# Relative attention on one core: where table products and head turns stand in a round, and near terms stored by groups of heads

## The chip, the cores and the metric

The kernel runs on one core of a Trainium2 chip. The time is device microseconds of one execution. Before the change the median of three runs is 849.56 us (848.85 to 850.91).

## The reference, cut to what matters

Six layers follow one another on 4 x 512 tokens of 128 channels, each added to its input. Only the second is touched, an attention of 16 heads of width 8 with relative positions: the score of query i and key j has, beside q·k, a term from the query and one from the key, both looked up by a bucket of the distance i - j.

```python
scores = jnp.einsum('bhqd,bhkd->bhqk', q, k) / scale
pos_k = (rel_embeddings @ Wk + bk).reshape(2 * ATT_SPAN, nH, d)
c2p_att = jnp.einsum('bhqd,hpd->bhqp', q, pos_k)
c2p = jnp.take_along_axis(c2p_att, c2p_pos, axis=-1)      # bucket of i - j
p2c_att = jnp.einsum('bhkd,hpd->bhkp', k, pos_k)
p2c = jnp.swapaxes(jnp.take_along_axis(p2c_att, p2c_pos, axis=-1), -1, -2)
probs = jax.nn.softmax(scores + (c2p + p2c) / scale, axis=-1)
ctx = jnp.einsum('bhqk,bhkd->bhqd', probs, v)
```

## The kernel before, in words

`relative_attend` (from L937) is one block in which every engine has its own program, written out in order, and waits for the others by semaphores.

**Tables.** For each of the 4 batches, 12 chunks of rows (c2p and p2c by bucket, and the plain q and k) are products of a weight with the normalised tokens (`row_products`, L1342 to L1346). ScalarE copies each chunk out with its bias (`copy_rows`, L1192 to L1200) into one of four row buffers, and SP stores it to DRAM (`store_chunk`, L1039 to L1049). The chunks of batches 0 and 1 (`EARLY` = 24) are computed ahead of the attention loop, the other 24 inside it, one in each of the quads 1 to 24, into the bank `ps_g`.

**Near terms.** Near the diagonal the bucket changes with the distance. For these 192 columns (`WIN`) a sum of both terms is built in the tile `near` from table rows that SP loads back: `near_part` (L1017 to L1031), on VectorE for batch 0 in two pieces of 32 query rows, on POOL for batches 1 to 3 in one piece of 64. `store_near` (L1154 to L1157) stores a piece over all 128 partitions, on POOL's queue, 48 KB to a partition for 64 rows. All stores count on one semaphore, `near_out`. A partition holds a head and a block of queries; 32 partitions are the four heads of a group. SP's `load_bias` (L1089 to L1094) loads from there, for one quad, two transfers of 64 partitions into `bias`, and for the first group of a batch it first waits for `near_out` (L1133, L1134). All other far distances have one bucket on each side and go through `store_far` and the stacked q and k.

**The loop.** 64 quads: 4 batches x 4 groups of heads x 4 blocks of 128 queries, in each of which the 4 heads of a group are handled together. The engines' programs meet in rounds. In round q:

- TensorE (L1419 to L1442): scores of quad q into four banks (L1384, it waits for VectorE's adds of quad q - 1); the heads of quad q - 3 turned (`turn_heads`, L1413 to L1417, into `ps_g`); the first two turns of quad q - 1 (L1396); the weighing of quad q - 2 by the values (L1409); the other two turns; then, in quads 1 to 24, a chunk's row product (L1346).
- VectorE (L1321 to L1329): copies of the last two turned quarters of quad q - 2 (L1294), four adds of the bias with a row minimum (L1307), the heads of quad q - 3 divided by their sums (`close_heads`, L1311 to L1319, a reciprocal at L1316 and a product at L1318). The first of these copies frees a turn bank for the first turn of the next round, the second for the second turn.
- ScalarE (L1234 to L1247): copies of the first two turned quarters of quad q - 1 (L1217), two exponentials, a copy of the heads into `headT` (L1231, one buffer), two exponentials (L1223), and then the row copy of the chunk.
- SP (L1118 to L1149): for a group of heads n and a block t the bias loads as soon as the quad four before is done, then a chunk's store, in a batch's first group the row loads of the next batch, in the second its far stores.

TensorE waits in L1425 for the row copy before it turns heads into the same bank:

```python
if 3 <= q:
    if EARLY <= cn < B * BATCH_CHUNKS:
        pe.wait_ge(rows_ready, cn + 1)
    turn_heads(q - 3)
```

Of the kernel before, what the change touches and what calls it, by code (L numbers as in the profile page):

```python
# [14 lines left out]
P = 128  # L15
# [40 lines left out]
WIN = 192  # L56
# [880 lines left out]
def relative_attend(nc, kept, name, x, xn, heads_out, consts, aside, dram):  # L937
# [4 lines left out]
    with ExitStack() as ctx:  # L942
# [15 lines left out]
        ROW_BUFS = 4  # L958
        EARLY = 2 * BATCH_CHUNKS

# [10 lines left out]
        probT = sb("probT", [P, 2, GROUP, T4, P])  # L971
        headT = sb("headT", [P, P])
        rate = sb("rate", [P, GROUP])
# [12 lines left out]
        rows_in, far_out = sem("rows_in"), sem("far_out")  # L986
        near_out = kept.enter_context(nc.semaphore(f"{name}_near_out"))
        near_steps, near_dve, near_pool = sem("near_steps"), sem("near_dve"), sem("near_pool")
# [17 lines left out]
        def chunk_side(m):  # L1006
            return m // (TABLE_CHUNKS + 1), m % (TABLE_CHUNKS + 1)

        def late_quad(cn):

            return cn - EARLY + 1

# [20 lines left out]
        with nc.Block() as block:  # L1033

            @block.sync
            def _(sp):
# [72 lines left out]
                for part in range(4):  # L1109
                    store_far(0, part)  # L1110
                for cn in range(2 * TABLE_CHUNKS, EARLY):
                    store_chunk(cn)
                    if cn == BATCH_CHUNKS + 5:
                        wait_stored(BATCH_CHUNKS)
                        sp.wait_ge(far_out, 64)
                        load_tiles(0)
                sp.wait_ge(filled, 1)

                for n in range(GROUPS_ALL):
# [9 lines left out]
                    for t in range(T4):  # L1129
                        if n:  # L1130

                            sp.wait_ge(neg_ready, 16 * (n - 1) + 4 * (t + 1))
                        if g == 0 and t == 0:  # L1133
                            sp.wait_ge(near_out, 16 * (len(NEAR_PIECES) + b))  # L1134
                        load_bias(n, t)
                        for cn in range(EARLY, B * BATCH_CHUNKS):
                            if n and late_quad(cn) == 4 * (n - 1) + t:
                                store_chunk(cn)
                        if g == 0 and b + 1 < B:

                            if t == 0:
                                wait_stored(BATCH_CHUNKS * (b + 1) + 2 * TABLE_CHUNKS)
                                if b == 0:
                                    sp.wait_ge(near_dve, len(NEAR_PIECES))
                                else:
                                    sp.wait_ge(near_pool, b)
                            for m in range(t, 2 * TABLE_CHUNKS, T4):
                                load_rows(b + 1, m)
                        if g == 1 and b + 1 < B:  # L1149
                            store_far(b + 1, t)  # L1150

            @block.gpsimd
            def _(pool):
                def store_near(b, q0, q1):  # L1154
                    n = (q1 - q0) // 8
                    dst = bass.AP(dram["near"].tensor, b * (P * 64 * WIN) + q0 * WIN, [(64 * WIN, P), (8 * WIN, n), (1, 8 * WIN)])
                    pool.dma_start(dst, view(near, q0 * WIN, (8 * WIN, n), (1, 8 * WIN))).then_inc(near_out, 16)  # L1157

# [14 lines left out]
                for b in range(1, B):  # L1173
                    pool.wait_ge(rows_in, 16 * ROW_LOADS * (b + 1))

                    pool.wait_ge(near_out, 16 * (len(NEAR_PIECES) + b - 1))
                    near_part(pool, 0, 64, between).then_inc(near_pool, 1)
                    pool.wait_ge(near_pool, b)
                    store_near(b, 0, 64)
                pool.wait_ge(near_out, 16 * (len(NEAR_PIECES) + B - 1))  # L1180

            @block.scalar
            def _(act):
# [42 lines left out]
                def copy_heads(q):  # L1226
                    act.wait_ge(weighed, q + 1)
                    if q:

                        act.wait_ge(heads_turned, q)  # L1230
                    nc.scalar.copy(headT[:, :], ps_c[:, 0:P]).then_inc(headT_ready, 1)  # L1231

                for q in range(QUADS + 3):
                    if 1 <= q <= QUADS:  # L1234
                        copy_turned(4 * (q - 1))
# [6 lines left out]
                    if q < QUADS:  # L1242
                        exp(4 * q + 2)
                        exp(4 * q + 3)
                    cn = EARLY + q - 1
                    if EARLY <= cn < B * BATCH_CHUNKS:
                        copy_rows(cn, ps_g[:, :])  # L1247

# [83 lines left out]
            def _(pe):  # L1332
# [80 lines left out]
                def turn_heads(q):  # L1413
                    pe.wait_ge(headT_ready, q + 1)
                    if q:
                        pe.wait_ge(heads_ready, q)
                    pe.transpose(ps_g[:, 0:P], headT[:, :], ident[:, :]).then_inc(heads_turned, 1)  # L1417
# [931 lines left out]
```

## Time and profile before

| | |
|---|---|
| median of 3 runs | 849.56 us (848.85 to 850.91) |
| the profiled execution, its own time | 848.5 us |
| its span, first to last instruction | 846.8 us |
| mean granted TensorE clock | 0.822 of full speed |
| TensorE matmul busy | 605.1 us (71%) |
| VectorE busy | 556.7 us (66%) |
| ScalarE busy | 430.8 us (51%) |
| POOL busy | 221.6 us (26%) |
| first score matmul, last closing of heads | 161.8 us, 499.0 us |

In the profile's rows PE is TensorE's matmuls, DVE VectorE, ACT ScalarE, and SPq the DMA queue of SyncE. A row of a timeline gives start, duration, engine, line, operation, output and inputs; "x8" are eight of them merged, and what stands in square brackets is the engine's idle time before and what ended it. An engine that is not the bottleneck may idle at no cost. A tile's prefix `l0am_` is the attention's name.

### The profile page before, as it was taken

How to read it: one execution, taken by the hardware profiler on the slowest of the kernel's cores; microseconds unless marked ns; L12 is line 12 of the kernel's file. 1: busy time of each engine (PE TensorE's matmuls, PEld its weight loads, DVE VectorE, ACT ScalarE, POOL GpSimd, SP SyncE). 2: the span in 40 equal slices, each digit the busy share in tenths (PEclk: the TensorE clock that was granted, in tenths of full speed). 3: DMA queues.
4: the chain of work that ended last, by engine and by line, in shares of the span. 5: the costliest groups of instructions: out<-in, count | busy, mean ns of one | idle time of the engine just before them, and what ended most of it. 6: DMA issues, size and time to landing. Idle time of an engine off the chain costs nothing. (4 is left out here: it accounts for less than half of the span.)

```text
span 846.8 us, 16700 instructions
## 1 busy us (share of the span) xinstructions
PE 605.1 (71%) x5246; PEld 429.6 (51%) x5246; DVE 556.7 (66%) x1957; ACT 430.8 (51%) x916; POOL 221.6 (26%) x267
## 2 busy tenths in 40 slices
PE   4588928419999997999799962509945743774781
PEld 3377915105665665666566642408943541442470
DVE  7511253817777776999699937832248999454897
ACT  2133514318887886888688841204524433643532
POOL 1743420003900670085000016273432002002000
PEclk9979958759999998999999986558986555997655
DMA  8579428999799969977945200865530000000001
GB/s 253 164 240 328 132 59 251 354 269 273 212 368 269 283 211 330 227 205 271 246 124 141 58 13 0 237 162 160 176 103 0 1 0 1 1 0 1 0 1 50
DMA packets 132134, 130.75 MB, mean 154 GB/s; under 512 B 29152, under 2 KB 109040, under 8 KB 131408
## 3 DMA queue, kind: packets, MB, share of 16 engines
q1 hardware_dynamic: 126208, 97.27, 41.7%
q0 software_dynamic: 3728, 31.36, 9.5%
q10 hardware_dynamic: 2112, 1.05, 0.5%
q8 instruction: 45, 0.74, 0.4%
q14 instruction: 41, 0.34, 0.1%
HBM read 73.38 MB, written 52.88 MB: 149 GB/s over the span
## 5 line engine op out<-in xcount | busy, mean ns | idle before, releaser
L1307 DVE CUSTOM_DVE_ANT_0 l0am_prob<-l0am_ps_s,l0am_bias 128x512 f32<-128x512 f32 x256 | 161.9, 688 | 64.6 <-PE l0am_ps_s L1384 35.5
L1223 ACT ACTIVATE l0am_prob<-l0am_prob,l0am_neg_top 128x512 f32<-128x512 f32 x256 | 172.1, 729 | 26.9 <-DVE l0am_neg_top L1307 26.7
L1396 PE MATMUL l0am_ps_t<-c_ident,l0am_prob 128*128 128x128 f32 x1024 | 140.0, 281 | 0.0
L1396 PEld LDWEIGHTS l0am_ps_t<-c_ident,l0am_prob 128*128 128x128 f32 x1024 | 115.5, 144 | 16.8 <-issue 16.4
L1384 PE MATMUL l0am_ps_s<-l0am_ks,l0am_qs 32*128 32x512 f32 x512 | 75.2, 657 | 35.9 <-DVE l0am_neg_top L1307 28.9
L1217 ACT COPY l0am_probT<-l0am_ps_t 128x512 f32<-128x512 f32 x128 | 69.2, 589 | 53.4 <-PE l0am_ps_t L1396 53.4
L1294 DVE COPY l0am_probT<-l0am_ps_t 128x512 f32<-128x512 f32 x128 | 82.0, 682 | 3.7 <-PE l0am_ps_t L1396 3.7
L691 DVE COPY l0f_xsT<-l0f_psT 128x128 f32<-128x128 f32 x46 | 13.4, 292 | 102.7 <-PE l0f_psT L775 102.7
L566 ACT ACTIVATE l0f_h<-l0f_psU,l0f_experts 128x128 f32<-128x128 f32 x184 | 52.6, 368 | 47.2 <-PE l0f_psU L785 46.1
L1409 PE MATMUL l0am_ps_c<-l0am_probT,l0am_v 128*9 128x128 f32 x2048 | 68.6, 275 | 0.9 <-issue 0.9
L1021 POOL TENSOR_TENSOR l0am_near<-l0am_rows_q,l0am_rows_k 128x352 f32<-128x352 f32 (+7 forms) x24 | 31.3, 1337 | 134.1 <-DMA l0am_rows_k<-position_k 134.1
L518 POOL DMA_INDIRECT token_results<-l0f_ys,l0f_token_i x46 | 43.9, 955 | 63.8 <-DVE l0f_ys L701 63.2
L785 PE MATMUL l0f_psU<-l0f_xsT,l0f_mine 128*128 128x128 f32 x368 | 54.7, 295 | 4.6 <-ACT l0f_h L566 1.9
L1409 PEld LDWEIGHTS l0am_ps_c<-l0am_probT,l0am_v 128*9 128x9 f32 x2048 | 49.8, 91 | 12.4 <-issue 11.3
L1027 POOL TENSOR_TENSOR l0am_near<-l0am_rows_q,l0am_rows_k 128x192 f32<-128x192 f32 (+6 forms) x96 | 54.0, 612 | 0.2
L785 PEld LDWEIGHTS l0f_psU<-l0f_xsT,l0f_mine 128*128 128x128 f32 x368 | 47.9, 203 | 8.7 <-issue 5.3
L1384 PEld LDWEIGHTS l0am_ps_s<-l0am_ks,l0am_qs 32*128 32x128 f32 x512 | 20.4, 186 | 62.8 <-DVE l0am_neg_top L1307 30.8
L508 POOL DMA_INDIRECT sorted_tokens<-l0f_xn,l0f_pos_i x32 | 31.3, 979 | 38.3 <-DVE l0f_pos_i L630 29.2
L1492 POOL TENSOR_TENSOR l0af_xn_shifted<-l0a_xn,l0af_bo 128x512 f32<-128x512 f32 x4 | 4.9, 1259 | 112.9 <-DMA l0af_ln_bias<-in_L_attn_ln_bias 112.9
L1417 PEld LDWEIGHTS l0am_ps_g<-c_ident,l0am_headT 128*128 128x128 f32 x64 | 9.1, 142 | 49.5 <-issue 29.9
L725 PE MATMUL l0f_psT<-c_ident,l0f_xn 128*128 128x128 f32 x32 | 9.5, 451 | 29.9 <-DVE l0f_xn L595 29.9
L775 PE MATMUL l0f_psT<-c_ident,l0f_xs 128*128 128x128 f32 x46 | 13.9, 302 | 23.6 <-DMA l0f_xs<-sorted_tokens 23.4
(307 smaller groups left out, 1068.7 us busy)
## 6 DMA issues: line engine op xcount, KB each, us to landing
l0am_bias<-near_terms SPq DMA_DIRECT2D x128, 192.0 KB, 4.4
near_terms<-l0am_near POOLq DMA_DIRECT2D x3, 6144.0 KB, 20.7
l0f_mine<-l0f_experts SPq DMA_DIRECT2D x46, 256.0 KB, 3.0
l0am_rows_k<-position_k SPq DMA_DIRECT2D x16, 448.0 KB, 6.6
near_terms<-l0am_near POOLq DMA_DIRECT2D x2, 3072.0 KB, 10.9
position_q<-l0am_rows SPq DMA_DIRECT2D x20, 224.0 KB, 4.1
l0am_rows_q<-position_q SPq DMA_DIRECT2D x20, 224.0 KB, 4.8
position_k<-l0am_rows SPq DMA_DIRECT2D x20, 224.0 KB, 3.8
```

The lines of the kernel that those rows point to most:

```text
L508: pool.indirect_dma_start(xs_dram[:, :], bass.IndirectOffsetOnAxis(ap=pos_i[:, t:t + 1], axis=0), xn[:, t, 0:XS_COLS], None).then_inc(scat ...
L518: pool.indirect_dma_start(ys_dram[:, :], bass.IndirectOffsetOnAxis(ap=token_i[:, s:s + 1], axis=0), ys[:, s % UNROLL, :], None).then_inc(y ...
L566: last = nc.scalar.activation(h[:, j, k, :], psU[:, s % 2, k, :], ACT.Gelu_apprx_tanh, bias=part_of(row, SLAB_B1 + k, 1))
L785: last = pe.matmul(psU[:, s % 2, k, :], mine[:, j, k * P:(k + 1) * P], xsT[:, j, :], start=True, stop=True)
L1027: last = engine.tensor_tensor(view(near, q0 * WIN + at, (WIN + 1, q1 - q0), (1, width)), view(rows_q, ROW_OF[pq] * 64 + q0, (1, q1 - q0), ...
L1217: nc.scalar.copy(probT[:, u // GROUP % 2, u % GROUP, :, :], ps_t[:, u % 2, :, :]).then_inc(copied_act, 1)
L1223: nc.scalar.activation(prob[:, k, :], prob[:, k, :], ACT.Exp, bias=neg_top[:, k:k + 1], scale=-1.0)\
L1294: dve.tensor_copy(probT[:, u // GROUP % 2, u % GROUP, :, :], ps_t[:, u % 2, :, :]).then_inc(copied_dve, 1)
L1307: dve.tensor_tensor_reduce(out=prob[:, k, :], in0=ps_s[:, j, :], in1=bias[:, j, at:at + S], scale=-1.0, scalar=HUGE, op0=ALU.add, op1=ALU.min,
L1384: pe.matmul(ps_s[:, j, :], qs[r, n % 2, t * P:t * P + P], ks[r, n % 2, :], start=True, stop=True, tile_position=(32 * j, 0)).then_inc(scor ...
L1396: last = pe.transpose(ps_t[:, u % 2, i, :], prob[:, u % SLOTS_, i * P:(i + 1) * P], ident[:, :])
L1409: last = pe.matmul(ps_c[32 * j:32 * j + DH + 1, 0:P], v[:, T4 * b + i, GROUP * g + j, :], probT[:, q % 2, j, i, :], start=(i == 0), stop=( ...
```

## The change

Four edits, all in `relative_attend`.

1. `EARLY` becomes 28: four more chunks are computed ahead of the loop; SP stores them between the bias loads of the first group. The other 20 stand in the quads 1, 2, 4, 5, 7, 8, ... 28, 29 (`LATE`), two in every three.
2. In those quads TensorE computes the product directly behind the scores, and ScalarE copies it at the head of its round.
3. The heads are turned at the end of TensorE's round, behind all turns; `headT` has two buffers. VectorE's program is unchanged.
4. `store_near` issues one DMA for each group of 32 partitions, each with its own semaphore; POOL builds and stores batches 1 to 3 in two pieces of 32 rows as well; SP waits, at the first block of each group of heads, for that group's semaphore alone.

```diff
-        EARLY = 2 * BATCH_CHUNKS
+        EARLY = 2 * BATCH_CHUNKS + 4
+        LATE = {1 + 3 * (cn - EARLY) // 2: cn for cn in range(EARLY, B * BATCH_CHUNKS)}
...
-        headT = sb("headT", [P, P])
+        headT = sb("headT", [P, 2, P])
...
-        near_out = kept.enter_context(nc.semaphore(f"{name}_near_out"))
+        near_out = [kept.enter_context(nc.semaphore(f"{name}_near_out{g}")) for g in range(GROUPS)]
...
-                        if g == 0 and t == 0:
-                            sp.wait_ge(near_out, 16 * (len(NEAR_PIECES) + b))
+                        if t == 0:
+                            sp.wait_ge(near_out[g], 16 * len(NEAR_PIECES) * (b + 1))
                         load_bias(n, t)
-                        for cn in range(EARLY, B * BATCH_CHUNKS):
-                            if n and late_quad(cn) == 4 * (n - 1) + t:
-                                store_chunk(cn)
+                        if n == 0:
+                            store_chunk(2 * BATCH_CHUNKS + t)
+                        elif 4 * (n - 1) + t in LATE:
+                            store_chunk(LATE[4 * (n - 1) + t])
...
                 def store_near(b, q0, q1):
-                    n = (q1 - q0) // 8
-                    dst = bass.AP(dram["near"].tensor, b * (P * 64 * WIN) + q0 * WIN, [(64 * WIN, P), (8 * WIN, n), (1, 8 * WIN)])
-                    pool.dma_start(dst, view(near, q0 * WIN, (8 * WIN, n), (1, 8 * WIN))).then_inc(near_out, 16)
+                    n, rows_, part = (q1 - q0) // 8, P // GROUPS, 64 * WIN
+                    for g in range(GROUPS):
+                        dst = bass.AP(dram["near"].tensor, (b * P + g * rows_) * part + q0 * WIN,
+                                      [(part, rows_), (8 * WIN, n), (1, 8 * WIN)])
+                        src = bass.AP(near[:, :].tensor, g * rows_ * part + q0 * WIN, [(part, rows_), (8 * WIN, n), (1, 8 * WIN)])
+                        pool.dma_start(dst, src).then_inc(near_out[g], 16)
...
-                    near_part(pool, 0, 64, between).then_inc(near_pool, 1)
-                    pool.wait_ge(near_pool, b)
-                    store_near(b, 0, 64)
+                    for k, (q0, q1) in enumerate(NEAR_PIECES):
+                        near_part(pool, q0, q1, between).then_inc(near_pool, 1)
+                        pool.wait_ge(near_pool, len(NEAR_PIECES) * (b - 1) + k + 1)
+                        store_near(b, q0, q1)
...
                 for q in range(QUADS + 3):
+                    if q in LATE:
+                        copy_rows(LATE[q], ps_g[:, :])
                     if 1 <= q <= QUADS:
                         copy_turned(4 * (q - 1))
...
-                    cn = EARLY + q - 1
-                    if EARLY <= cn < B * BATCH_CHUNKS:
-                        copy_rows(cn, ps_g[:, :])
...
                     if q < QUADS:
                         score(q)
-                    cn = EARLY + q - 2
-                    if 3 <= q:
-                        if EARLY <= cn < B * BATCH_CHUNKS:
-                            pe.wait_ge(rows_ready, cn + 1)
-                        turn_heads(q - 3)
+                    if q in LATE:
+                        cn = LATE[q]
+                        pe.wait_ge(rows_ready, cn)
+                        if q >= 4:
+                            pe.wait_ge(heads_ready, q - 3)
+                        row_products(cn, ps_g[:, :])
...
                         turn(4 * (q - 1) + 2)
                         turn(4 * (q - 1) + 3)
-                    cn = EARLY + q - 1
-                    if EARLY <= cn < B * BATCH_CHUNKS:
-                        if cn == EARLY + 1:
-                            pe.wait_ge(rows_ready, cn)
-                        if 3 <= q:
-                            pe.wait_ge(heads_ready, q - 2)
-                        row_products(cn, ps_g[:, :])
+                    if 3 <= q:
+                        if q in LATE:
+                            pe.wait_ge(rows_ready, LATE[q] + 1)
+                        turn_heads(q - 3)
```

## Rows read from the trace of the kernel before

**Rows 1.** Engines by stretch, 338 to 390 us (busy times, granted clock, DMA share, GB/s).

```profile
338.00:390.00 52.00, 52.00 (x698) 35.53 (x695) 49.34 (x146) 45.23 (x87) 27.02 (x39) 1.00 0.89 203
```

**Rows 2.** Timeline of TensorE, a round with a product (start us, duration us).

```profile
225.98 1.14 PE L1384 MATMUL l0am_ps_s<-l0am_ks,l0am_qs 32*128 32x512 f32 x8
...
230.16 1.02 PE L1346 MATMUL l0am_ps_g<-l0am_xnT,l0w_wext 128*112 128x512 f32 x2
231.11 1.14 PE L1384 MATMUL l0am_ps_s<-l0am_ks,l0am_qs 32*128 32x512 f32 x8
```

**Rows 3.** Timeline of TensorE, a plain round.

```profile
351.15 1.14 PE L1384 MATMUL l0am_ps_s<-l0am_ks,l0am_qs 32*128 32x512 f32 x8
352.22 0.33 PE L1417 MATMUL l0am_ps_g<-c_ident,l0am_headT 128*128 128x128 f32 x1
352.39 1.04 PE L1396 MATMUL l0am_ps_t<-c_ident,l0am_prob 128*128 128x128 f32 x8
353.35 1.06 PE L1409 MATMUL l0am_ps_c<-l0am_probT,l0am_v 128*9 128x128 f32 x32
354.35 1.09 PE L1396 MATMUL l0am_ps_t<-c_ident,l0am_prob 128*128 128x128 f32 x8
355.37 1.14 PE L1384 MATMUL l0am_ps_s<-l0am_ks,l0am_qs 32*128 32x512 f32 x8
```

**Rows 4.** Timeline of VectorE, the same round.

```profile
352.31 0.69 DVE L1307 CUSTOM_DVE_ANT_0 l0am_prob<-l0am_ps_s,l0am_bias 128x512 f32<-128x512 f32 x1 [0.17 <-PE l0am_ps_s L1384]
...
354.76 0.18 DVE L1316 RECIPROCAL l0am_rate<-l0am_ps_g 128x4 f32<-128x4 f32 x1
...
355.08 1.28 DVE L1294 COPY l0am_probT<-l0am_ps_t 128x512 f32<-128x512 f32 x2
```

**Rows 5.** Timeline of all engines at the loop's end.

```profile
498.14 0.27 ACT L1231 COPY l0am_headT<-l0am_ps_c 128x128 f32<-128x128 f32 x1 [2.80 <-PE l0am_ps_c L1409]
...
498.46 0.33 PE L1417 MATMUL l0am_ps_g<-c_ident,l0am_headT 128*128 128x128 f32 x1 [0.38 <-ACT l0am_headT L1231]
498.82 0.18 DVE L1316 RECIPROCAL l0am_rate<-l0am_ps_g 128x4 f32<-128x4 f32 x1 [1.59 <-PE l0am_ps_g L1417]
```

**Rows 6.** Timeline of TensorE, the scores after its two long stalls and the next.

```profile
331.94 2.09 PE L1384 MATMUL l0am_ps_s<-l0am_ks,l0am_qs 32*128 32x512 f32 x8 [4.88 <-DMA l0am_ks<-stacked_k]
...
338.49 1.14 PE L1384 MATMUL l0am_ps_s<-l0am_ks,l0am_qs 32*128 32x512 f32 x8
...
414.73 1.43 PE L1384 MATMUL l0am_ps_s<-l0am_ks,l0am_qs 32*128 32x512 f32 x8 [4.43 <-DVE l0am_neg_top L1307]
...
420.52 1.14 PE L1384 MATMUL l0am_ps_s<-l0am_ks,l0am_qs 32*128 32x512 f32 x8
```

**Rows 7.** Timeline of POOL, the two stores of batch 0 and batch 2's work.

```profile
160.05 0.60 POOL L1157 DMA_DIRECT2D near_terms<-l0am_near  x1 [32.62 <-DVE l0am_near L1027]
169.54 0.56 POOL L1157 DMA_DIRECT2D near_terms<-l0am_near  x1 [8.89 <-DVE l0am_near L1027]
...
282.83 10.44 POOL L1021 TENSOR_TENSOR l0am_near<-l0am_rows_q,l0am_rows_k 128x352 f32<-128x352 f32 x8 [49.99 <-DMA l0am_rows_k<-position_k]
...
311.63 0.56 POOL L1157 DMA_DIRECT2D near_terms<-l0am_near  x1 [0.30 <-POOL l0am_near L1027]
```

**Rows 8.** Timeline of all engines where the first bias is loaded and used.

```profile
179.82 1.31 SPq L1094 DMA_DIRECT2D l0am_bias<-near_terms  x2
...
184.60 0.69 DVE L1307 CUSTOM_DVE_ANT_0 l0am_prob<-l0am_ps_s,l0am_bias 128x512 f32<-128x512 f32 x1 [15.37 <-DMA l0am_bias<-near_terms]
```

**Rows 9.** DMA from 394 to 405 us, inside batch 3's store (queues; issues with KB, us to landing).

```profile
DMA packets 160, 4.73 MB, mean 430 GB/s; under 512 B 0, under 2 KB 64, under 8 KB 64
...
q0 software_dynamic: 95, 4.67, 100.2%
...
l0am_bias<-near_terms SPq DMA_DIRECT2D x5, 192.0 KB, 15.0
```

**Rows 10.** DMA from 409.5 to 413 us, the backlog of bias loads behind that store.

```profile
DMA packets 1075, 0.81 MB, mean 231 GB/s; under 512 B 66, under 2 KB 1066, under 8 KB 1073
```

More of the change, by code:

```diff
@@ L1007, in chunk_side @@
             return m // (TABLE_CHUNKS + 1), m % (TABLE_CHUNKS + 1)
-        def late_quad(cn):
-            return cn - EARLY + 1
         def view(what, offset, *dims):
@@ L1110, in _ @@
                     store_far(0, part)
-                for cn in range(2 * TABLE_CHUNKS, EARLY):
+                for cn in range(2 * TABLE_CHUNKS, 2 * BATCH_CHUNKS):
                     store_chunk(cn)
@@ L1145, in _ @@
                                 else:
-                                    sp.wait_ge(near_pool, b)
+                                    sp.wait_ge(near_pool, len(NEAR_PIECES) * b)
                             for m in range(t, 2 * TABLE_CHUNKS, T4):
@@ L1154, in store_near, with wait_near_stored @@
                 def store_near(b, q0, q1):
-                    n = (q1 - q0) // 8
-                    dst = bass.AP(dram["near"].tensor, b * (P * 64 * WIN) + q0 * WIN, [(64 * WIN, P), (8 * WIN, n), (1, 8 * WIN)])
-                    pool.dma_start(dst, view(near, q0 * WIN, (8 * WIN, n), (1, 8 * WIN))).then_inc(near_out, 16)
+                    n, rows_, part = (q1 - q0) // 8, P // GROUPS, 64 * WIN
[4 more added lines that the diff above has]
+                        pool.dma_start(dst, src).then_inc(near_out[g], 16)
+                def wait_near_stored(batches):
+                    for g in range(GROUPS):
+                        pool.wait_ge(near_out[g], 16 * len(NEAR_PIECES) * batches)
                 pool.wait_ge(xn_ready, T4)
@@ L1174, in _ @@
                     pool.wait_ge(rows_in, 16 * ROW_LOADS * (b + 1))
-                    pool.wait_ge(near_out, 16 * (len(NEAR_PIECES) + b - 1))
-                    near_part(pool, 0, 64, between).then_inc(near_pool, 1)
-                    pool.wait_ge(near_pool, b)
-                    store_near(b, 0, 64)
-                pool.wait_ge(near_out, 16 * (len(NEAR_PIECES) + B - 1))
+                    wait_near_stored(b)
+                    for k, (q0, q1) in enumerate(NEAR_PIECES):
+                        near_part(pool, q0, q1, between).then_inc(near_pool, 1)
+                        pool.wait_ge(near_pool, len(NEAR_PIECES) * (b - 1) + k + 1)
+                        store_near(b, q0, q1)
+                wait_near_stored(B)
             @block.scalar
@@ L1227, in copy_heads @@
                     act.wait_ge(weighed, q + 1)
-                    if q:
-                        act.wait_ge(heads_turned, q)
-                    nc.scalar.copy(headT[:, :], ps_c[:, 0:P]).then_inc(headT_ready, 1)
+                    if q >= 2:
+                        act.wait_ge(heads_turned, q - 1)
+                    nc.scalar.copy(headT[:, q % 2, :], ps_c[:, 0:P]).then_inc(headT_ready, 1)
                 for q in range(QUADS + 3):
+                    if q in LATE:
+                        copy_rows(LATE[q], ps_g[:, :])
                     if 1 <= q <= QUADS:
@@ L1416, in turn_heads @@
                         pe.wait_ge(heads_ready, q)
-                    pe.transpose(ps_g[:, 0:P], headT[:, :], ident[:, :]).then_inc(heads_turned, 1)
+                    pe.transpose(ps_g[:, 0:P], headT[:, q % 2, :], ident[:, :]).then_inc(heads_turned, 1)
                 for q in range(QUADS + 3):
```

## Prediction

> **What bounds the kernel now.** I read the page's share table and 40 slices first, then the attention loop by stretches, then one round of it engine by engine, then its waits. The page's chain of what ended last is no help here: it ends in the last layer. The loop is a series of rounds, one for each quad of heads, and a round's length is the distance between two starts of the score matmuls. From 338 to 390 us TensorE is busy all the time at a granted clock of 1.00, its upper level, 2.4 GHz [rows 1]. So a round there is TensorE's own sequence. It comes in two kinds. A plain round takes 4.22 us: scores 1.07, heads 0.17, two turns 0.96, weigh 1.00, two turns 1.02 [rows 3]. A round that also computes a table chunk takes 5.13 us: the product occupies 0.95 from its start to the next scores [rows 2]. Before there are 24 of these (quads 1 to 24) and 38 plain ones between the starts of quad 1 and quad 63. VectorE is nearly as full: it waits 0.17 us in a plain round and no more [rows 4]. So a wait of more than a few tenths put on VectorE must come out on TensorE.
>
> The second thing to see is the stalls. TensorE idles 4.88 us for a transfer of keys and 4.43 us behind a late bias; after each the round runs slowly, 6.55 and 5.79 us from start to start, 2.33 and 1.57 above 4.22 [rows 6]. Each lies inside a 6,144 KB store of near terms issued by POOL at the end of its work on a batch [rows 7]. In such a store the POOL queue moves 4.67 MB in 11 us, some 425 GB/s, and bias loads take 15.0 us to land [rows 9]. At the loop's start VectorE waits 15.37 us for the first bias, which SP may load only when all of batch 0's near terms are stored [rows 8].
>
> **The change part by part.** The sum is made against the profiled execution, 848.5 us (span 846.8 and 1.7 around it), which is 1.1 below the median of 849.56.
>
> *Four chunks computed ahead of the loop.* They leave four rounds: 4 x (5.13 - 4.22) = -3.6 us [rows 2, 3]. Their products, copies and waits for free row buffers lie in the 15.37 us in which VectorE waits for the bias [rows 8]; without that cover they cost at least four rounds' worth, 3.6. Their four stores go onto SP's queue between the bias loads of the first group, one issue each; I count them with the start below.
>
> *Products behind the scores, spread over quads 1 to 29.* TensorE's work is the same; 20 rounds keep a product. The heads' weight load no longer follows a row copy, but nothing between 5.13 and 5.17 (the parts of [rows 3] plus 0.95) says which; I take +0.03 x 20 = +0.6. ScalarE's copy of the rows moves to the head of its round. It has 6.8 us of idle in the 52 of [rows 1], and in a product round the product gives it 0.95 more, about what the copy needs.
>
> *Heads turned at a round's end.* VectorE's program is not changed: after its four bias adds it closes the heads of three quads ago, then copies the last two turned quarters, then adds again. Before, the heads were turned right after the scores, long before VectorE came to them. Now it waits. From the start of the heads matmul to the reciprocal is 0.36 us (498.46 to 498.82) [rows 5]; from the reciprocal to the copies 0.32; the two copies take 1.28 [rows 4]; a semaphore to the next engine about 0.05 (498.14 + 0.27 to 498.46) [rows 5]. The second turn of the next round needs the second copy, so it starts 0.36 + 0.32 + 1.28 + 0.05 = 2.01 us after the heads. From there TensorE has one turn (0.48), the weigh (1.00), two turns (1.02) to the next heads: 4.51 us in all, against 4.22. A plain round gets 0.29 us longer. In a product round the product fills that wait, so it costs nothing. Plain rounds with a closed head before them: quads 6 to 27 by threes (8) and 30 to 62 (33), 41 in all: 41 x 0.29 = +11.9 us. The adds then end 1.96 + 2.45 + about 0.1 = 4.51 after the heads, ahead of the next scores at 4.51 + 0.17, so no second wait is added. After the last scores the same delay comes once with nothing to hide it: 0.3 to 1.3, I take +1.
>
> *Near terms stored by groups of 32 partitions.* No row shows a store of 32 partitions. The two nearest are the present store over 128 partitions at 425 GB/s [rows 9] and a backlog of bias loads, each over 64 partitions, that keeps the queues full and still moves 231 GB/s [rows 10]. A group's store has fewer partitions than either and lies beyond the second, so I take 231, and keep 425 as the other end. Of the second end I am not sure: its packets are small, and small packets could be the reason. A 3,072 KB piece then takes 13.6 us (7.4 at the other end).
>
> The Trainium skill speaks against this edit (SBUF — State Buffer, Door 1: The DMA port swizzle): a transfer over partitions 0 to 31 reaches 8 of 16 ports and tends to 218 GB/s. The trace agrees as far as 231 against 425 goes; by 218 a piece would take 14.4 us and the total would come out some 4 us above mine.
>
> Start: the first piece is issued at 160.05, and both have landed when SP loads the bias at 179.82 [rows 7, 8]; of these 19.8 us 14.8 are 6.29 MB at 425 and 5.0 the rest. With 27.2 in place of 14.8 the store ends near 192.3. Group 0's last part is through about 10 us earlier, but the bias load it releases starves behind the other groups, as the 15.0 us landings show [rows 9]. First add at about 192.1 instead of 184.6: +7.5. At 425 group 0 is free near 174, its load gets through as the rest ends, near 180.4: -4.2. Once group 0 waits for less, what is late next is SP's order: the table stores and row loads ahead of the second bias.
>
> Stalls: each later batch now has two bursts instead of one, about 18 us apart (half of POOL's 28.8 us, 282.83 to 311.63, plus more instructions; POOL idles 50 us before, so doubling it would do no harm) [rows 7]. A bias load is issued at the end of one quad's adds and needed by those four quads later: 3 x 4.22 + 1.76 = 14.4 us before, 3 x 4.51 + 2.05 = 15.6 with the longer rounds. A burst shrinks from 14.8 to 13.6. So a stall of 4.43 shrinks by 2.4 to about 2.0. Three of the bursts meet plain rounds: 6. Removed are 4.88 + 4.43 + 2.33 + 1.57 = 13.2. Whether a stall of 2 brings a slow round no row shows; I take none (bounds 0 and 3 x 2.33). Net -7.2. At 425 a burst takes 7.4 and nothing remains: -13.2.
>
> Sum: -3.6 + 0.6 + 11.9 + 1.0 + 7.5 - 7.2 = +10.2 on 848.5, or about 860 against the median.
>
> **The rivals.** *A. The group stores run at full rate* (other end of the row bounds). The sum is -3.6 + 0.6 + 11.9 + 1.0 - 4.2 - 13.2 = -7.5: 842. For it: the present store shows that one queue reaches 425 with packets of a partition each, and a group keeps such packets, half as long [rows 9]. Against it: the 231 of [rows 10]. It decides where a piece takes less than about 10 us. Chance 0.38. A rule of the Trainium skill would bring this about (DMA: Bandwidth & Descriptors, The descriptor swizzle): an engine is picked from the partition, partitions 0 to 63 on engines 0 to 7 and the rest on 8 to 15, so that groups 0 and 2 would run side by side and a piece would take no longer than now; no run here shows it for 32 rows.
>
> *B. The heads' wait costs nothing*, while stores are slow: if the turns did not have to wait for VectorE's second copy, 11.9 and 1.0 go: -2.7, 847. For it, only that 0.17 us of slack and some overlap could take part of the 0.29 [rows 4]; against it, the order on VectorE is fixed. Chance 0.07, half of it below 847.
>
> *C. The stores are slow and every burst stalls the loop as one did before* (+7 more): 867. Chance 0.08, held in the range's upper part.
>
> **How the numbers follow.** Forecast 0.47, A 0.38, B 0.07, C 0.08. The point is the likeliest case, 860, whose own range is 852 to 868 (start 0 to +10, stalls -13 to 0). The range reaches to A: 838 to 868. About 0.3% (2.5 us) is what a measurement of this kernel can tell from no change. A gives faster in most of its chance; its slow edge, B and the forecast's fast edge give 0.12 for no change; slower is 0.48, faster 0.40.
>
> **What would show it.** Right: plain rounds of 4.5 us from scores to scores, with the turns waiting for VectorE's copies and VectorE's reciprocal waiting for the heads; product rounds of 5.1 to 5.2, 20 of them, ending at quad 29; a near piece that takes 13 us or more; first add after 190 us. Wrong: plain rounds still at 4.22 (then B); near pieces done in 8 us and the first add near 180 (then A); a loop that stalls for 4 us or more in a burst (then C); any wait of ScalarE's row copy that delays a turn, which I have at nothing.

## The result, and the profile after

| | before | after |
|---|---|---|
| median of 10 runs each, same chip | 849.24 us | 890.65 us (886.52 to 896.58) |
| ratio, 95% interval | | 1.0495 [1.0461, 1.0529] |
| profiled execution, span | 848.5, 846.8 us | 887.6, 885.9 us |
| mean granted TensorE clock | 0.822 | 0.826 |

The change makes the kernel 41 us slower. The direction forecast was right; the size, +10, was not, and the time lies outside the range. The spans differ by 39.1 us. I split them at the starts of the score matmuls of the 64 quads:

| part of the span | before | after | difference | forecast |
|---|---|---|---|---|
| to the scores of quad 1 | 187.18 | 202.39 | +15.2 | +7.5 |
| 62 rounds at their undisturbed lengths | 283.2 | 292.9 | +9.7 | +8.9 |
| stalls and slow rounds between | 17.6 | 29.6 | +12.0 | -7.2 |
| last scores to last closing of heads | 11.0 | 13.4 | +2.4 | +1.0 |

The rest of the kernel is the same within 0.2 us. An undisturbed round is taken at 5.12 us with a product and 4.22 without before, at 5.11 and 4.54 after.

The rounds came out about as worked out; the start and the stalls did not. First the stretch of [rows 1], in the same columns:

```profile
338.00:390.00 52.00, 47.11 (x556) 29.99 (x558) 37.93 (x114) 37.49 (x70) 3.89 (x10) 0.93 1.03 255
```

TensorE is no longer busy throughout (47.11 of 52), its granted clock is 0.93 on the mean, and the DMA engines are full. A plain round outside the bursts, in the timeline of TensorE (before: [rows 3]):

```profile
470.23 0.27 PE L1422 MATMUL l0am_ps_g<-c_ident,l0am_headT 128*128 128x128 f32 x1
470.43 1.14 PE L1389 MATMUL l0am_ps_s<-l0am_ks,l0am_qs 32*128 32x512 f32 x8
471.69 1.22 PE L1401 MATMUL l0am_ps_t<-c_ident,l0am_prob 128*128 128x128 f32 x8
472.85 1.06 PE L1414 MATMUL l0am_ps_c<-l0am_probT,l0am_v 128*9 128x128 f32 x32
473.84 1.09 PE L1401 MATMUL l0am_ps_t<-c_ident,l0am_prob 128*128 128x128 f32 x8
474.77 0.27 PE L1422 MATMUL l0am_ps_g<-c_ident,l0am_headT 128*128 128x128 f32 x1
474.97 1.14 PE L1389 MATMUL l0am_ps_s<-l0am_ks,l0am_qs 32*128 32x512 f32 x8
```

The same round on VectorE (before: [rows 4]):

```profile
470.54 0.18 DVE L1321 RECIPROCAL l0am_rate<-l0am_ps_g 128x4 f32<-128x4 f32 x1 [0.49 <-PE l0am_ps_g L1422]
...
470.87 1.28 DVE L1299 COPY l0am_probT<-l0am_ps_t 128x512 f32<-128x512 f32 x2
472.06 0.68 DVE L1312 CUSTOM_DVE_ANT_0 l0am_prob<-l0am_ps_s,l0am_bias 128x512 f32<-128x512 f32 x1
```

470.43 to 474.97 is 4.54 us. The heads matmul starts at 470.23, VectorE's reciprocal at 470.54 after a wait of 0.49, the two copies at 470.87, and the turns stretch from 1.04 to 1.22 us since the second waits for the second copy. This is the chain of the forecast, link by link. A product round, TensorE again (before: [rows 2]), and behind it the first round of a burst:

```profile
242.06 1.14 PE L1389 MATMUL l0am_ps_s<-l0am_ks,l0am_qs 32*128 32x512 f32 x8
243.13 1.11 PE L1351 MATMUL l0am_ps_g<-l0am_xnT,l0w_wext 128*112 128x512 f32 x2
...
247.17 1.14 PE L1389 MATMUL l0am_ps_s<-l0am_ks,l0am_qs 32*128 32x512 f32 x8
...
249.59 1.05 PE L1414 MATMUL l0am_ps_c<-l0am_probT,l0am_v 128*9 128x128 f32 x31
255.31 0.28 PE L1414 MATMUL l0am_ps_c<-l0am_probT,l0am_v 128*9 128x128 f32 x1 [4.66 <-issue]
...
257.32 2.09 PE L1389 MATMUL l0am_ps_s<-l0am_ks,l0am_qs 32*128 32x512 f32 x8
```

The product directly behind the scores costs nothing: 5.11 us from 242.06 to 247.17. The next round takes 10.15, and after it the scores run at 2.09 in place of 1.14 us. The 4.66 us of idle in the middle of the weighing are not a wait for the bias: the loads for this round (quad 9) were issued from 231.48 on and had landed at 235.93. The profile puts them down to "issue", a wait for nothing that it shows; the last section comes back to it. What fills the DMA engines at that time is POOL's queue. Its stores, from POOL's timeline (before: [rows 7]), and the DMA view of 238 to 252 us (before: [rows 9]):

```profile
235.20 1.97 POOL L1158 DMA_DIRECT2D near_terms<-l0am_near  x4 [0.29 <-POOL l0am_near L1024]
...
254.08 1.98 POOL L1158 DMA_DIRECT2D near_terms<-l0am_near  x4 [0.29 <-POOL l0am_near L1024]
```

```profile
DMA packets 307, 2.87 MB, mean 205 GB/s; under 512 B 56, under 2 KB 194, under 8 KB 194
...
q0 software_dynamic: 164, 2.75, 99.4%
...
l0am_bias<-near_terms SPq DMA_DIRECT2D x3, 192.0 KB, 15.5
```

The queue q0 fills 99.4% of the sixteen engines' time and moves 2.75 MB in 14 us, 196 GB/s, where [rows 9] had 425. Put as engine time for each megabyte (share x 16 x length / MB) it is 81 us against 38: every engine is busy, and each packet takes twice as long (1.86 us for 24 KB, the median over all near stores, where the 24 KB packets of batch 0 took 0.92 before). A piece of 3.15 MB so lasts some 16 us, the next follows 18.9 us later, and a bias load issued in between takes 15.5 us to land. Now the start, from the timeline of all engines (before: [rows 7, 8]):

```profile
161.80 2.05 POOL L1158 DMA_DIRECT2D near_terms<-l0am_near  x4 [33.65 <-DVE l0am_near L1024]
171.28 1.93 POOL L1158 DMA_DIRECT2D near_terms<-l0am_near  x4 [7.43 <-DVE l0am_near L1024]
...
184.17 2.81 SPq L1091 DMA_DIRECT2D l0am_bias<-near_terms  x2
184.32 0.69 ACT L1205 ACTIVATE l0am_rows<-l0am_ps_s,l0w_row_bias 112x512 f32<-112x512 f32 x1 [15.39 <-DMA stacked_q<-l0am_rows]
196.96 0.69 ACT L1205 ACTIVATE l0am_rows<-l0am_ps_s,l0w_row_bias 112x512 f32<-112x512 f32 x1 [11.95 <-DMA stacked_k<-l0am_rows]
...
197.70 2.09 PE L1389 MATMUL l0am_ps_s<-l0am_ks,l0am_qs 32*128 32x512 f32 x8 [31.38 <-ACT l0am_rows L1205]
199.81 0.69 DVE L1312 CUSTOM_DVE_ANT_0 l0am_prob<-l0am_ps_s,l0am_bias 128x512 f32<-128x512 f32 x1 [28.81 <-PE l0am_ps_s L1389]
```

VectorE's first add, at 184.60 before, comes at 199.81, and what it waits for last is not the bias: it waits for the scores, these for ScalarE's row copies of the four early chunks, and those for a row buffer, whose last store to a table took 32.8 us from issue to landing behind the near terms. But the bias had only just come: the two loads issued from 184.17 on took 11.2 and 13.5 us, and the second landed at 198.33, 1.5 us before the add. Without the wait for the scores the add could hardly have come before 198.4.

### The profile page after: what moved, and what is told of

Same layout as the page of the kernel before. It is cut to its first block and busy times, and to the rows that moved or that the text cites. A ratio compares the mean times of both kernels' runs of the same rounds, so it can differ in the third digit from the quotient of the medians.

```text
span 885.9 us, 16856 instructions
## 1 busy us (share of the span) xinstructions
PE 617.1 (70%) x5246; PEld 428.1 (48%) x5246; DVE 557.1 (63%) x1957; ACT 435.4 (49%) x916; POOL 248.7 (28%) x390
## 5 line engine op out<-in xcount | busy, mean ns | idle before, releaser
L1401 PE MATMUL l0am_ps_t<-c_ident,l0am_prob 128*128 128x128 f32 x1024 | 149.3, 285 | 10.8 <-issue 4.7
L1389 PE MATMUL l0am_ps_s<-l0am_ks,l0am_qs 32*128 32x512 f32 x512 | 77.6, 678 | 42.2 <-ACT l0am_rows L1205 31.4
L1223 ACT COPY l0am_probT<-l0am_ps_t 128x512 f32<-128x512 f32 x128 | 73.0, 587 | 40.1 <-PE l0am_ps_t L1401 39.6
L691 DVE COPY l0f_xsT<-l0f_psT 128x128 f32<-128x128 f32 x46 | 13.4, 292 | 102.1 <-PE l0f_psT L775 102.1
L1024 POOL TENSOR_TENSOR l0am_near<-l0am_rows_q,l0am_rows_k 128x128 f32<-128x128 f32 (+4 forms) x192 | 67.8, 404 | 0.5
L1321 DVE RECIPROCAL l0am_rate<-l0am_ps_g 128x4 f32<-128x4 f32 x64 | 11.7, 182 | 53.6 <-PE l0am_ps_g L1422 53.6
L1205 ACT ACTIVATE l0am_rows<-l0am_ps_s,l0w_row_bias 112x512 f32<-112x512 f32 (+1 forms) x28 | 18.8, 687 | 53.2 <-DMA stacked_q<-l0am_rows 22.5
L1351 PE MATMUL l0am_ps_s<-l0am_xnT,l0w_wext 128*112 128x512 f32 (+1 forms) x56 | 30.5, 706 | 5.9 <-ACT l0am_rows L1205 5.2
```

Of the source, the lines that this page charges most:

```text
L1024: last = engine.tensor_tensor(view(near, q0 * WIN + at, (WIN + 1, q1 - q0), (1, width)), view(rows_q, ROW_OF[pq] * 64 + q0, (1, q1 - q0), ...
L1223: nc.scalar.copy(probT[:, u // GROUP % 2, u % GROUP, :, :], ps_t[:, u % 2, :, :]).then_inc(copied_act, 1)
L1389: pe.matmul(ps_s[:, j, :], qs[r, n % 2, t * P:t * P + P], ks[r, n % 2, :], start=True, stop=True, tile_position=(32 * j, 0)).then_inc(scor ...
L1401: last = pe.transpose(ps_t[:, u % 2, i, :], prob[:, u % SLOTS_, i * P:(i + 1) * P], ident[:, :])
```

## The experiments

Theory 1: the loss lies in the form of the near stores, and in it in which partitions one transfer reads (1a); rivals within it are the number of DMAs and the number of partitions of each. Theory 2: the heads' wait costs more than the rounds show. Theory 3: the four early chunks hold the start by themselves. Ratios are to the kernel before, run on the same chip, with 95% intervals.

**The near pieces whole again**, all else as changed, except that there is nothing to release by group: SP waits once for each batch, for the whole piece. The same holds for every form of the store below that is not by groups.

```diff
-                    for g in range(GROUPS):
-                        dst = bass.AP(dram["near"].tensor, (b * P + g * rows_) * part + q0 * WIN,
-                                      [(part, rows_), (8 * WIN, n), (1, 8 * WIN)])
...
+                    dst = bass.AP(dram["near"].tensor, b * (P * 64 * WIN) + q0 * WIN, [(64 * WIN, P), (8 * WIN, n), (1, 8 * WIN)])
+                    pool.dma_start(dst, view(near, q0 * WIN, (8 * WIN, n), (1, 8 * WIN))).then_inc(near_out[0], 16)
```

> The changed kernel, with each near piece stored by one DMA over all 128 partitions again; everything else stays, the two pieces per batch too. Theory 1 (stores of 32 partitions run at half the rate, about 185 GB/s, and what SP has queued starves behind them): the first add goes back from 199.8 us to about 185, the 29 us of stalls in the loop fall to 3 to 6, the time to 848 to 856. Rival (the two pieces per batch, or the chunks computed ahead of the loop, make the delay): the time stays above 878.

849.88 us, 1.0011 [0.998, 1.0041]. First add at 183.68, no stall after quad 5, plain rounds 4.54 and product rounds 5.11 as in the changed kernel. The group stores cost 41 us; the other edits together with the two pieces come to nothing. POOL's queue inside a burst, 240 to 249 us, moves 3.15 MB in 9 us:

```profile
q0 software_dynamic: 139, 3.15, 93.2%
```

**Four DMAs for a piece, each over all 128 partitions** and 8 rows.

```diff
-                    for g in range(GROUPS):
+                    for r0 in range(q0, q1, 8):
+                        dst = bass.AP(dram["near"].tensor, b * (P * 64 * WIN) + r0 * WIN, [(64 * WIN, P), (8 * WIN, 1), (1, 8 * WIN)])
```

> The changed kernel, with each near piece stored by four DMAs of 768 KB as in the change, but each over all 128 partitions and 8 query rows. Theory 1 (the span of partitions sets the rate): near the kernel with whole pieces, 848 to 858. Rival (four DMAs where one was, their issue on POOL and their landings, make the delay): above 878.

851.16 us, 1.0036 [1.0008, 1.0064], first add 183.25, no stall after quad 4. As many DMAs of the same 768 KB: their number is not the cause.

**Heads behind the scores in quads without a product.**

```diff
                     if q < QUADS:
                         score(q)
+                    if 3 <= q and q not in LATE:
+                        turn_heads(q - 3)
...
-                    if 3 <= q:
-                        if q in LATE:
-                            pe.wait_ge(rows_ready, LATE[q] + 1)
+                    if 3 <= q and q in LATE:
+                        pe.wait_ge(rows_ready, LATE[q] + 1)
```

> The changed kernel, with the heads turned directly behind the scores again in the quads without a product. Theory 2 (the late heads hold back VectorE's copies, and these the turns): plain rounds behind a plain round go from 4.54 to 4.22 us, 32 of them, and a little at the end: 10 to 12 us less, about 879. Plain rounds behind a product round stay at 4.54, since there the heads still come late. Rival (the rounds are longer for ScalarE's exponentials, which the profile names as what the turns wait for): within 3 us of the changed kernel, 888 to 893.

882.91 us, 1.0428 [1.035, 1.0507]: some 6 us less than the changed kernel by the ratios, where 10 to 12 were expected. A plain round behind a plain one is back at 4.22, so it was the late heads and not ScalarE's exponentials that made it longer:

```profile
456.16 1.14 PE L1389 MATMUL l0am_ps_s<-l0am_ks,l0am_qs 32*128 32x512 f32 x8
457.24 0.33 PE L1422 MATMUL l0am_ps_g<-c_ident,l0am_headT 128*128 128x128 f32 x1
457.40 1.04 PE L1401 MATMUL l0am_ps_t<-c_ident,l0am_prob 128*128 128x128 f32 x8
...
460.38 1.14 PE L1389 MATMUL l0am_ps_s<-l0am_ks,l0am_qs 32*128 32x512 f32 x8
```

One behind a product round takes 4.43, not the 4.54 expected: there the heads of the round before still come last. Of the gain in the rounds the bursts took a part back: rounds of 13.41 (quad 12), 12.24 (27), 8.53 (42) and 7.82 (45) us.

**Only 24 chunks ahead of the loop.** `EARLY` is 24 again, the other 24 products stand in quads 1 to 24.

```diff
-        EARLY = 2 * BATCH_CHUNKS + 4
-        LATE = {1 + 3 * (cn - EARLY) // 2: cn for cn in range(EARLY, B * BATCH_CHUNKS)}
+        EARLY = 2 * BATCH_CHUNKS
+        LATE = {1 + cn - EARLY: cn for cn in range(EARLY, B * BATCH_CHUNKS)}
```

> The changed kernel with 24 chunks ahead of the loop again and a product in each of the quads 1 to 24. Rival (the four chunks ahead of the loop, whose copies wait for row buffers, hold up the first scores): the first add goes back to about 185, the time to about 880. Theory 1 (the slow stores hold up the bias as well): the first scores come at once, but the first add comes no earlier than 195, since the bias lands no earlier; the time is 884 to 894, with four more rounds that carry a product.

889.44 us, 1.0505 [1.0427, 1.0583]. The scores are back at 162.26, but VectorE's first add moves only from 199.81 to

```profile
194.86 0.69 DVE L1310 CUSTOM_DVE_ANT_0 l0am_prob<-l0am_ps_s,l0am_bias 128x512 f32<-128x512 f32 x1 [25.75 <-DMA l0am_bias<-near_terms]
```

So of the 15.2 us of the start some 10 are the slow store itself (194.86 - 184.60 = 10.3). The early chunks' part on top of it is less sure: 5.0 by this trace, but only 1.2 by that of the kernel above with the heads behind the scores, which is alike up to the loop and has its first add at 196.02. Four more product rounds cost 2.3 us (4 x 0.57), and the times of this kernel and the changed one cannot be told apart.

**Two DMAs of 64 partitions, as halves and as stripes.** The first kernel stores partitions 0 to 63 and 64 to 127, the second the even and the odd ones.

```diff
+                    for h in range(2):
+                        dst = bass.AP(dram["near"].tensor, (b * P + 64 * h) * part + q0 * WIN, [(1 * part, 64), (8 * WIN, n), (1, 8 * WIN)])
...
+                        dst = bass.AP(dram["near"].tensor, (b * P + 1 * h) * part + q0 * WIN, [(2 * part, 64), (8 * WIN, n), (1, 8 * WIN)])
```

> The changed kernel, each near piece stored by two DMAs of 1536 KB, one over partitions 0 to 63 and one over 64 to 127. Theory 1a (what counts is which partitions a transfer spans; half of the 128 in one block reaches half of the rate, as the Trainium skill, SBUF, Door 1: The DMA port swizzle, has it for 0 to 31 and for 0 to 63 alike): the near stores move some 190 GB/s as in the changed kernel, the time is 880 to 893. Theory 1b (what counts is how many partitions a transfer has, 2 of 32 to an engine, 4 of 64): clearly better than the changed kernel and the same as the next one, 850 to 870.

> The same two DMAs of 1536 KB and 64 partitions, but the even partitions in one and the odd ones in the other, so that each spans all 128. Theory 1a: full rate, some 400 GB/s, and a time near the kernel with whole pieces, 848 to 856. Theory 1b: the same as with the two halves.

Halves: 896.51 us, 1.053 [1.0443, 1.0616], a little above the range of theory 1a. Stripes: 853.42 us, 1.0037 [1.0008, 1.0066], with no stall after quad 4 but 0.3 us in quad 9. The DMA view inside a burst, halves (239 to 251 us), then stripes (242 to 250):

```profile
q0 software_dynamic: 124, 2.65, 103.2%
...
l0am_bias<-near_terms SPq DMA_DIRECT2D x2, 192.0 KB, 15.4
```

```profile
q0 software_dynamic: 140, 3.05, 101.7%
...
l0am_bias<-near_terms SPq DMA_DIRECT2D x3, 192.0 KB, 8.4
```

By the same working a megabyte takes 75 us of engine time in halves and 43 in stripes (43 also in the whole pieces). Size, number and partition count are the same in both, and so is SP's wait: the halves are as slow as the changed kernel without any release by group.

**Four DMAs of 32 partitions, each every fourth one.**

```diff
-                    for g in range(GROUPS):
+                    for h in range(4):
+                        dst = bass.AP(dram["near"].tensor, (b * P + h) * part + q0 * WIN, [(4 * part, 32), (8 * WIN, n), (1, 8 * WIN)])
```

> The changed kernel with as many transfers of as many partitions as it has, four of 32 for each piece, but each over every fourth partition (0, 4, 8, ... then 1, 5, 9, ...) in place of 32 neighbours; nothing is released by group, SP waits once for each batch for all four. Theory: which partitions a transfer spans sets its rate. Then a 24 KB packet of POOL's queue takes about 0.92 us, the bursts move 320 us' worth of bytes at 320 to 380 GB/s, no round after quad 5 stalls, the first add is at 183 to 188 and the time 848 to 857. Rival: 32 partitions at a time are too few, wherever they lie: packets of 1.9 us, bursts at 180 to 205 GB/s, stalls of 2 to 9 us in the bursts and 883 to 897.

850.25 us, 1.0028 [0.9995, 1.006], first add 184.68, no stall after quad 4, and 39 us a megabyte from 241 to 249 us:

```profile
q0 software_dynamic: 160, 2.75, 84.3%
```

This is the changed kernel's store in all but the partitions of each transfer, the rows that they go to and the release by group, and the whole loss is gone.

**Halves read, stripes written.** Partitions and rows of main memory changed together so far; here the partitions read are the halves and the rows written the stripes.

```diff
-                        dst = bass.AP(dram["near"].tensor, (b * P + 64 * h) * part + q0 * WIN, [(1 * part, 64), (8 * WIN, n), (1, 8 * WIN)])
+                        dst = bass.AP(dram["near"].tensor, (b * P + h) * part + q0 * WIN, [(2 * part, 64), (8 * WIN, n), (1, 8 * WIN)])
```

> In the striped stores the partitions that are read and the rows of the table in main memory that are written changed together. This kernel parts them: two DMAs for each piece, one reads partitions 0 to 63 and the other 64 to 127, as in the version with halves, but the first writes the even rows of the table and the second the odd ones, as in the version with two stripes of 64. The near terms of a head so land in another head's row; the amount of work is the same. Theory: the partitions read set the rate. Then the bursts run at 170 to 220 GB/s, rounds stall in them as in the version with halves, and the time is 880 to 900. Rival: the rows written set it: bursts at 320 to 380 GB/s, no stall after quad 5, 846 to 858.

896.38 us, 1.0546 [1.0487, 1.0605]; 73 us a megabyte, from 242 to 250 us:

```profile
q0 software_dynamic: 92, 1.74, 99.5%
```

The partitions read set the rate, not the rows written. The Trainium skill has the rule (SBUF — State Buffer, Door 1: The DMA port swizzle): the port follows from some bits of the partition's number, so that partitions 0 to 31 and 0 to 63 both reach the same 8 of 16 ports. Worked out from these bits, every second or every fourth partition reaches all 16. All eight forms agree with it: 128 partitions at once with 64, 32 or 8 rows, stripes of 64 and of 32 are fast; blocks of 32, of 64, and of 64 to striped rows are at half.

**What the rest of the change is worth.** Whole pieces together with the heads behind the scores (the two edits above):

> The changed kernel with both repairs: near pieces stored whole (two per batch), heads behind the scores in quads without a product. Theory: the two costs add. 849.9 of the kernel with whole pieces, less 32 plain rounds by 0.32 us, 9 by 0.11 and about 2 at the end: 836 to 839. If the two costs overlap (the longer rounds were cover for the stores), a stall of 2 to 5 us comes back in the later stores: 840 to 844.

839.0 us, 0.9883 [0.985, 0.9915]. And the kernel before with nothing but POOL's batches 1 to 3 built and stored in two whole pieces:

```diff
-                    near_part(pool, 0, 64, between).then_inc(near_pool, 1)
-                    pool.wait_ge(near_pool, b)
-                    store_near(b, 0, 64)
+                    for k, (q0, q1) in enumerate(NEAR_PIECES):
+                        near_part(pool, q0, q1, between).then_inc(near_pool, 1)
+                        pool.wait_ge(near_pool, len(NEAR_PIECES) * (b - 1) + k + 1)
+                        store_near(b, q0, q1)
```

> The kernel before, with one edit: POOL builds and stores batches 1 to 3 in two whole pieces of 32 query rows. Theory: the loop's stalls of 14.6 us go, since a burst is half as long: 834 to 837. Rival (a burst of half the length still stalls rounds of 4.22 us): 840 or more.

833.97 us, 0.9832 [0.9798, 0.9866]: the best version, 16 us below the changed kernel with whole pieces. No round from quad 4 on stalls. Its stretches inside what were the bursts:

```profile
321.00:373.00 52.00, 52.00 (x722) 36.06 (x720) 49.54 (x151) 45.48 (x87) 16.01 (x35) 1.00 0.98 241
380.00:432.00 52.00, 52.00 (x719) 36.11 (x721) 49.53 (x149) 45.39 (x87) 11.56 (x33) 1.00 0.76 214
```

TensorE is busy for all of the 52 us at a granted clock of 1.00, while POOL builds and stores. Then the four early chunks on top of that version (`EARLY` 28, before's order):

> The kernel before, with two edits: two whole pieces per batch, and 28 chunks ahead of the loop, the other 20 in quads 1 to 20. Theory: four rounds of 5.12 us become rounds of 4.22: 3.6 us less than with two pieces alone, 830 to 834, since the four copies are done before the first bias lands. Rival (the chunks ahead delay SP's first bias load, which stands behind their stores): no gain, 834 to 838.

834.86 us, 0.9844 [0.9812, 0.9875]: no gain. Four rounds are plain now, but SP issues the four chunks' stores ahead of the first bias load, while the second near piece of batch 0 is on its way. SP's queue with the early chunks, then without them:

```profile
164.60 11.17 SPq L1049 DMA_DIRECT2D position_q<-l0am_rows  x4
184.11 1.32 SPq L1094 DMA_DIRECT2D l0am_bias<-near_terms  x2
```

```profile
180.66 1.31 SPq L1094 DMA_DIRECT2D l0am_bias<-near_terms  x2
```

SP has issued the stores by 175.8; the bias load waits for the near piece, which lands 13.9 us after its issue, without the early chunks 10.8. It shares the DMA engines with their stores. The scores of quad 1 start at 191.18 in place of 187.64. The 3.5 us are what the rounds gave. These are single traces, and the starts of like kernels differ as much (see the end); that nothing is gained is shown by the times. Last, the group stores alone on top of the two pieces (the changed kernel's `store_near` and SP's wait by group):

> The kernel before with POOL's batches 1 to 3 in two pieces, and every piece stored by groups of 32 neighbouring partitions with a release for each group; order of TensorE, table chunks and heads as before. It is the version with two whole pieces (834) with the group stores alone on top. Theory: the group stores cost the same here as on top of the whole change, 41 us, most of it at the start (10, without the four early chunks' 5) and in the bursts: 866 to 880, product rounds at 5.12 and plain rounds at 4.22 outside the bursts, first add near 195. Rival: the bursts hurt more where rounds are shorter, because a bias load has 14.4 us instead of 15.6: 880 to 890. Other rival: the group release gives something back once heads and early chunks are out of the way: under 850.

879.51 us, 1.0369 [1.0293, 1.0446]: 45.5 above the version with whole pieces. The time lies at the top of the first theory's range and its cost above the 41; whether shorter rounds make the bursts a little dearer, as the rival has it, the interval does not tell. The first add is at 196.38, quad 27's round takes 14.19 us.

The ratios make a chain, in shares of 849 us: two pieces -14, four early chunks +1, products behind the scores with the heads of those rounds +3, heads at the end of plain rounds +11, group stores +41; together +42. The links of +1 and +3 are no larger than the intervals, and the order matters: on top of the two pieces alone the group stores cost 45.5.

## Why the prediction was wrong, step by step

- **Heads at a round's end, +11.9: right.** 4.54 us measured against 4.51, and the links of the chain stand in the rows above; 41 rounds by 0.32 are 13.1. Undone in the quads without a product, the step gives 10.9 us by the ratios (0.9883 to 1.0011), the end of the loop included. Rival B falls with it.
- **Products behind the scores, +0.6: close.** 5.11 where 5.12 to 5.13 stood, so nothing in the rounds. In the traces its step of +3 in the chain lies in quads 1 to 4, which hold 8.6 us of waits against 5.3, and in nine plain rounds of 4.43 behind product rounds (+1.9), less 1.2 us of an earlier start.
- **Tail, +1.0: 2.4 measured.** Right in kind; the delay comes in each of the last rounds, not once.
- **Near terms "stored by groups of 32 partitions", at 231 GB/s: wrong in size.** 185 GB/s from 166 to 196 us (5.55 MB in 30 us), 196 to 219 over 14 us inside later bursts. The backlog of small bias loads [rows 10] was not a bound from below. The 218 of the Trainium skill (SBUF — State Buffer, Door 1: The DMA port swizzle) would have been nearer. Rival A is refuted. The rule for the choice of engines (the Trainium skill, DMA: Bandwidth & Descriptors, The descriptor swizzle) is stated there for a transfer to 128 partitions; carried over to 32, it would have let groups 0 and 2 run side by side at full rate. Here q0 filled 99.4% of all sixteen engines and moved no more, and the four parts of the first piece landed one after another, at 168.4, 171.8, 176.0 and 180.0.
- **Start, +7.5: 15.2 measured.** Some 10 of it is the store, whose last part landed at 197.2 where 192.3 stood. The rest, between 1 and 5 us by the traces, fell out of a step taken at nothing: that the early chunks' "waits for free row buffers lie in the 15.37 us in which VectorE waits for the bias". The same change lengthened the transfers that free these buffers: the row copies waited 15.39 and 11.95 us, and the scores until 197.70. I had costed each edit against the trace of before, not against the store that I made slow one paragraph later. Even with whole pieces the early chunks gained nothing: there the near piece that the first bias waits for shares the DMA engines with their stores, and took 3 us longer to land.
- **"A burst shrinks from 14.8 to 13.6. So a stall of 4.43 shrinks by 2.4 to about 2.0.", net -7.2: +12.0 measured.** This is the step that failed most. A burst takes 16 to 17 us, more than the 15.6 that a bias load has, and the second begins 18.9 us after the first, so a batch has one disturbance of some 36 us (18.9 and the 17 of the second) where it had one of 14.8. From quad 5 on the rounds take 24.6 us more than undisturbed. Of these 10.5 lie in quads 12, 25, 27, 28 and 45, where a late bias or late keys hold TensorE or VectorE, as I had it. But 12.9 lie in quads 9, 11 and 41, where TensorE stops between two matmuls though the bias of the round has long landed: a wait that my sum does not have at all, and whose cause stays open (last section). Batch 1, which is not among the three bursts that I counted, lost 10.5 us (quads 9 to 12 took 29.84 where 19.30 are undisturbed), 8.3 of it in two rounds with such a stop. And slow rounds follow stalls, which I had left out though [rows 6] showed two:

```profile
355.65 2.09 PE L1389 MATMUL l0am_ps_s<-l0am_ks,l0am_qs 32*128 32x512 f32 x8 [3.11 <-DMA l0am_ks<-stacked_k]
```

```profile
355.60:361.40 5.80, 5.75 (x21) 2.78 (x23) 0.52 (x1) 1.27 (x2) 0.00 (x0) 0.50 0.68 211
```

The first row is TensorE's timeline, the second the stretch behind it. After 3.11 us of idle the granted clock is 0.50, the level of 1.2 GHz, for 5.8 us, and that round takes 7.98 us in place of 5.11. Rival C had the right pattern, a loop that stalls in every burst, at too low a price.
- **Two pieces in place of one, -13.2 at the end of 425:** stored whole they bring it, -14 us, alone. I had the gain, but only as the other end of a term of the group stores, and did not see that it was an edit by itself.

## What to carry to other kernels

Splitting a store by partitions is not free because the bytes are the same: ask which ports of the SBUF each part reaches. Here blocks of 32 or 64 neighbours ran at half the rate; parts by rows, or of every fourth partition, ran at full rate. Cutting a large background transfer into pieces shorter than the slack of the small loads that pass through the same engines, with a pause between them, was worth 14 us here; slow pieces that followed each other were as one long one. When one edit lengthens a transfer, every other edit whose cost was hidden beside a wait must be costed again in the new timeline, above all those whose buffers that transfer frees.

## What the runs showed that I had not expected

- Idle time put down to "issue" in the middle of a group of matmuls that waits for no data. TensorE stops between two alike turns in quad 41 of the changed kernel:

```profile
419.94 0.30 PE L1401 MATMUL l0am_ps_t<-c_ident,l0am_prob 128*128 128x128 f32 x1
423.21 1.75 PE L1401 MATMUL l0am_ps_t<-c_ident,l0am_prob 128*128 128x128 f32 x7 [2.98 <-issue]
```

In the DMA view of that gap (419.5 to 423.5 us) the instruction queues have a packet each, among 24 KB packets of the near store:

```profile
q8 instruction: 1, 0.02, 1.4%
q14 instruction: 1, 0.01, 0.5%
```

Between the scores of quads 1 and 63 such idle time adds up to 9.4 us after, to 0.9 to 8.6 in the five other kernels with stores at half rate (1.5 with the halves, where late bias loads make the stalls instead), and to nothing in the kernel before and the seven others with stores at full rate. So it comes with the slow stores. That the engine waited for its code behind them is argued from this, not shown: no run took the code's loads out of the burst.
- A plain round that follows a product round takes 4.43 us even when its own heads are turned early (whole pieces, heads behind the scores): one late closing seems to reach into the next round.
- The start varies by more than the rounds: the two versions with whole pieces and four early chunks, alike up to the loop, had the first add at 183.68 and 187.36, while their product rounds agreed within 0.01 us.
